# Row sums of the adjacency: adding the tiles on GpSimd and VectorE, or forming them on TensorE with a stationary column of ones

## What was changed

GpSimd's twelve additions and VectorE's three are gone. While a tile J of the transposed adjacency is used in layer 0, TensorE also multiplies it by a stationary column of ones, four products of 512 columns into row 0 of `psB`, ahead of that tile's four aggregate products. After the last tile ScalarE copies the 2048 sums, which lie along one row, to SBUF (`sum_row`). The first projection waits for that copy, since it writes the same banks. Sixteen products with one contraction row each turn the row into the layout with one node per partition, now between the projections of chunks 0 and 1.

```diff
-JADD = 13
-        acc_rows = parts0[:, 0:2, :].rearrange("p q n -> p (q n)").bitcast(F32)
+        sum_row = parts0[0:1, 0:2, :].rearrange("p q n -> p (q n)").bitcast(F32)
...
# GpSimd
-            pl.wait_ge(s_adjT[0], 16)
-            for J in range(1, JADD):
-                pl.wait_ge(s_adjT[J], 16)
-                if J > 1:
-                    pl.wait_ge(s_accrow, J - 1)
-                pl.tensor_tensor(acc_rows, adjT_sb[:, 0, :] if J == 1 else acc_rows, adjT_sb[:, J, :], ALU.add).then_inc(s_accrow, 1)
...
# ScalarE
+            def copy_sums():
+                act.wait_ge(s_sumrow, 1)
+                for h in range(H):
+                    act.activation(sum_row[:, h * HW:(h + 1) * HW], psB[h][0:1, :], ACT.Copy).then_inc(s_sumrowc, 1)
...
+                if l == 0:
+                    copy_sums()
                 copy_Y(l, 0)
...
# VectorE, behind pack(0) to pack(2)
-            u = U[:, :, :].rearrange("p t d -> p (t d)")
-            for J in range(JADD + 1, T):
-                dve.wait_ge(s_adjT[J - 1], 16)
-                dve.wait_ge(s_adjT[J], 16)
-                link(nc.vector.tensor_tensor(u, adjT_sb[:, JADD, :] if J == JADD + 1 else u, adjT_sb[:, J, :], ALU.add))
-            dve.wait_ge(s_accrow, JADD - 1)
-            nc.vector.tensor_tensor(acc_rows, acc_rows, u, ALU.add).then_inc(s_accall, 1)
-            dve.wait_ge(s_accall, 1)
...
# TensorE, in aggregate(l), for each tile J
+                    if l == 0:
+                        for c in range(NC):
+                            ins = mm(psB[c // 2][0:1, c % 2 * CW:(c % 2 + 1) * CW], ones_col[:, :],
+                                     adjT_sb[:, J, c * CW:(c + 1) * CW], J == 0, J == T - 1)
+                        if J == T - 1:
+                            ins.then_inc(s_sumrow, 1)
...
# TensorE, in project(l, c)
                 if k == 0:
                     pe.wait_ge(s_w, N_W)
+                    pe.wait_ge(s_sumrowc, H)
...
-                    if l == 0 and c == 1:
-                        pe.wait_ge(s_accall, 1)
+                    if l == 0 and c == 0:
                         for t in range(T):
-                            ins = mm(psS[1][:, t:t + 1], acc_rows[:, t * P:(t + 1) * P], ones_col[:, :])
+                            ins = mm(psS[1][:, t:t + 1], sum_row[:, t * P:(t + 1) * P], ones_col[0:1, :])
                         ins.then_inc(s_rs, 1)
```

More of the change, by code:

```diff
@@ L176, in build @@
         s_adjT = [sem(f"adjT_landed{J}") for J in range(T)]
-        s_accrow = sem("adjT_tile_added")
-        s_accall = sem("adjT_added_up")
+        s_sumrow = sem("row_sums_along_a_row")
+        s_sumrowc = sem("row_sums_copied")
         s_zfree = sem("Z_bank_read")
```

## The program it belongs to

```python
# x: 2048 x 128, adj: 2048 x 2048, about 1% nonzero, float32
x = layernorm(x + relu(adj @ (x @ kernel) + bias))                      # layer 0
r = sum(adj, axis=1)
d = rsqrt(r + 1e-6)
x = layernorm(x + (d[:,None] * (adj + I) * d[None,:]) @ (x @ weight))    # layer 1
x = layernorm(x + x @ W_self + (adj @ x / clip(r, 1)) @ W_neigh)         # layer 2
# layer 3: sum_j adj[i,j] * gelu(s[i] + d[j] + msg_b), an update, gelu, two layernorms
```

## Where the time went without the edit

| | |
|---|---|
| median of 3 runs | 838.26 us (834.28 to 840.88) |
| profiled execution, its time | 838.01 us |
| its span | 836.2 us |
| PE busy | 639.1 us (76%) |
| PE weight loads busy | 371.0 us (44%) |
| VectorE (DVE) busy | 688.6 us (82%) |
| ScalarE (ACT) busy | 388.9 us (47%) |
| GpSimd (POOL) busy | 474.1 us (57%) |
| chain that ended last | DVE 45%, PE 30%, POOL 12%, issue 6%, DMA 4%, ACT 3% |

### Profiler output for the unedited kernel

The page is one execution under the profiler, slowest core; times in us unless marked ns, Lnnn a source line. Parts: engine busy times, 40 slices in busy tenths (PEclk is TensorE's granted clock), DMA queues, the critical chain, the costliest instruction groups (busy, mean ns, idle before and its releaser), DMA issues.

```text
span 836.2 us, 8639 instructions
## 1 busy us (share of the span) xinstructions
PE 639.1 (76%) x2387; PEld 371.0 (44%) x2416; DVE 688.6 (82%) x2329; ACT 388.9 (47%) x448; POOL 474.1 (57%) x475
## 2 busy tenths in 40 slices
PE   3994459994999389799765766755799959869883
PEld 1441245443544365455333434433456536446542
DVE  4999987999999999688647898999988676787763
ACT  3010103610364033787544574746677646666622
POOL 4995001420142007777777777757677777777760
PEclk9997556997799696899998786978899979979987
DMA  9960100321032111415163727324235343445530
GB/s 341 420 281 25 51 0 1 101 76 50 1 114 87 51 55 54 154 50 52 49 42 73 88 53 102 51 43 51 44 54 51 51 60 55 53 66 52 46 64 18
DMA packets 24379, 65.48 MB, mean 78 GB/s; under 512 B 7541, under 2 KB 12794, under 8 KB 20362
## 3 DMA queue, kind: packets, MB, share of 16 engines
q0 software_dynamic: 13472, 28.40, 24.5%
q1 hardware_dynamic: 8832, 31.53, 10.0%
q10 hardware_dynamic: 2026, 4.98, 1.7%
HBM read 62.72 MB, written 2.10 MB: 78 GB/s over the span
## 4 chain that ended last, share of the span: by engine, by line
DVE 45%; PE 30%; POOL 12%; issue 6%; DMA 4%; ACT 3%; PEldq 0%; DVEq 0%; POOLq 0%; SPq 0%; ACTq 0%
PE ps L808 19%; DVE cjunk L649 13%; POOL adjT_sb L402 12%; PE psB L808 11%; DVE cpos L629 8%; DVE cand L626 7%; DMA adjT_sb<-msg_dst_rows,jslot 3%; DVE bn L575 2%; DVE keys L639 2%; DVE adjT_sb L735 2%; DVE cwork L641 1%; DVE X L587 1%; DMA X<-in_x 1%; DVE cwork L633 1%; DVE ckey L636 1%
## 5 line engine op out<-in xcount | busy, mean ns | idle before, releaser
L402 POOL DMA_INDIRECT adjT_sb<-msg_dst_rows,jslot x385 | 377.3, 980 | 175.1 <-issue 113.4
L735 DVE SCALAR_TENSOR_TENSOR adjT_sb<-adjT_sb,psB 128x1024 f32<-128x1024 f32 x192 | 226.8, 1218 | 91.0 <-PE psB L808 79.8
L521 ACT ACTIVATE adjT_sb<-adjT_sb 128x1024 f32<-128x1024 f32 x192 | 217.8, 1146 | 113.4 <-DVE adjT_sb L735 113.4
L808 PE MATMUL ps<-adjT_sb,ident 128*128 128x512 f32 (+3 forms) x408 | 192.0, 589 | 20.6 <-DMA adjT_sb<-msg_dst_rows,jslot 20.5
L808 PE MATMUL ps<-adjT_sb 128*128 128x128 f32 (+1 forms) x770 | 111.5, 290 | 74.5 <-DVE adjT_sb L744 53.5
L808 PEld LDWEIGHTS ps<-adjT_sb 128*128 128x128 f32 x770 | 108.1, 204 | 123.9 <-issue 63.9
L808 PE MATMUL ps<-adjT_sb,X 128*128 128x512 f32 x256 | 115.1, 611 | 14.4 <-DMA adjT_sb<-in_adjT 14.4
L649 DVE SCALAR_TENSOR_TENSOR cjunk<-ckey,keys,cand 128x64 f32<-128x64 f32 (+1 forms) x385 | 117.8, 372 | 0.6
L808 PEld LDWEIGHTS ps<-adjT_sb,ident 128*128 128x128 f32 x408 | 78.7, 199 | 88.1 <-issue 41.7
L808 PE MATMUL psB<-parts,sel_bf 128*128 128x512 bf16 x355 | 102.6, 404 | 9.6 <-ACT adjT_sb L540 3.8
L373 POOL TENSOR_TENSOR xs<-xs,parts 128x1024 f32<-128x1024 f32 x6 | 12.8, 2126 | 136.4 <-ACT parts L456 136.4
(11 more groups left out here) (116 smaller groups left out, 537.9 us busy)
## 6 DMA issues: line engine op xcount, KB each, us to landing
adjT_sb<-in_adjT SPq DMA_DIRECT2D x16, 1024.0 KB, 7.7
pack_in<-in_adj SPq DMA_DIRECT2D x11, 1024.0 KB, 5.0
adjT_sb<-msg_dst_rows,jslot POOLq DMA_INDIRECT x385, 2.9
pack_in<-in_adj ACTq DMA_DIRECT2D x4, 1024.0 KB, 5.1
xs<-in_adj POOLq DMA_DIRECT2D x24, 128.0 KB, 2.9
msg_dst_rows<-adjT_sb SPq DMA_DIRECT2D x4, 256.0 KB, 2.3
out<-adjT_sb SPq DMA_DIRECT2D x4, 256.0 KB, 3.5
pack_in<-in_adjV ACTq DMA_DIRECT2D x1, 256.0 KB, 2.8
```

Of the source, the lines that this page charges most:

```text
L402: pl.indirect_dma_start(edge[:, g % RING, k, :], None, table, bass.IndirectOffsetOnAxis(ap=jslot[:, FIRST[g] + k:FIRST[g] + k + 1], axis=0 ...
L521: act.activation(gel[:, h, :], dT[:, h * HW:(h + 1) * HW], ACT.Gelu, bias=sT[:, bass.ds(col, 1)] if not isinstance(col, int) else sT[:, co ...
L735: nc.vector.scalar_tensor_tensor(out=junk[:, h, :], in0=gel[:, h, :], scalar=1.0, in1=psB[h][:, :], op0=ALU.mult, op1=ALU.mult, accum_out= ...
L808: return nc.tensor.matmul(out_, l, r, start=start, stop=stop)
```

## A guess before measuring

VectorE bounded this part before; TensorE's layer 0 aggregation was to become the path. 128.5 + 9 + 5 + 4 + 6.3 = 153 us, 11 late; 838.3 + 11 = 849.5 us, between 843 and 855.

## Timing with the edit

The edit cost 3.1% of the run time.

| | before | after |
|---|---|---|
| median | 837.50 us (834.28 to 840.88, 4 runs) | 865.18 us (863.90 to 867.26, 4 runs) |
| ratio, 95% interval | | 1.0314 (1.0278 to 1.0350) |
| profiled execution, span | 838.01 us, 836.2 us | 867.26 us, 865.4 us |
| PE busy | 639.1 us | 698.5 us |
| DVE busy | 688.6 us | 645.5 us |

The kernel became 27.7 us slower. TensorE is busy for 59.4 us more, VectorE for 43.1 us less, GpSimd for 52.5 us less. The first lines come from the groups by form of the kernel after, 0 to 165 us (busy, mean ns | idle before); they answer to the earlier trace rows.

What follows compares the result with a forecast made beforehand.

Steps and rivals of the forecast that it cites:

- The main cause: Layer 0 aggregation: 64 added products of 512 moving columns take another 55 to 58 us on TensorE and become the path.
- The balance up to the next pack: Behind layer 0's aggregates: the norms end near 153 us instead of 141.5, 11 us late, moving the kernel's end equally.
- One stationary column costs as much as 128: Sum products in layer 0: priced like the aggregate products, since the moving columns are the same; 55 to 58 us added.
- The way to a faster kernel that was named: One-column products at half the price: aggregation ends near 101 us, norms at 125, kernel 822 us; faster by over 1%: 0.1.
- Aggregation ends at 127 to 130 us: End of layer 0's aggregates on TensorE with the sum products added, instead of 72 us.
- All at the full clock: TensorE behind the aggregates: projection 2.8 us, row sums 3.5, projection 2.8; the second chunk reaches VectorE after 9 us.
- 9 us of VectorE: VectorE before the norms end: about 5 us for moments, scaling terms and chunk 0, then 4 us for chunk 2.
- Half of the times: Layer 0 projections and row sums: full clock halves earlier times, a projection taking 2.8 us instead of about 5.6.
- What GpSimd's additions cost: Removed 49.7 us of GpSimd, costly only where it slowed VectorE's packs; VectorE ready at 110 us at latest, perhaps 80.
- The rest: Later aggregates have slack beneath the packs and add nothing; ScalarE's two copies fit under the last aggregate products.

## Looking back

### Why the prediction was wrong

**The main cause, which was forecast and holds.** The direction was right and the size was not: 11 us slower were forecast. The kernel is 27.7 us slower because TensorE was given 64 more float32 products with 512 moving columns in the one stage where it then is the longest engine. With 60 of the 64 left out the kernel took 806.7 us instead of 865.2, and its aggregates ended at 77.0 us instead of 134.1. TensorE had about 44 us in this stage between the end of the aggregates (72.2 us) and the row sums for which it waited until 116.6, and 11.6 of them went to the first two projections; the sum products took 16 x 3.52 = 56.3.

**The balance up to the next pack.** The next pack starts 25.4 us later (166.98 against 141.59 us), where the forecast had 11. Of this 17.5 us are the aggregates ending at 134.1 where VectorE's additions had ended at 116.6. Another 9.1 us are the first two projections (3.3 and 5.8 us): before, they ran between 95.8 and 107.4 us, while TensorE had nothing else to do; now they stand on the path. The row-sum products became 1.0 us shorter. That sums to 25.6. The profiled execution shows some more behind it: the following pack is 27.3 us late (194.90 against 167.62 us), since a VectorE instruction that takes 0.34 us elsewhere fell under a GpSimd subtraction and took 2.22. The delay is still 27.0 us right behind the norms of layer 2 (330.83 against 303.79 us); the spans of the two profiled executions differ by 29.2, and the last 2 us are not explained. The medians differ by 27.7. (The forecast's total was 838.3 + 11.3 = 849.6 us, written as 838.3 + 11 = 849.5.)

**One stationary column costs as much as 128: right.** 3.52 us for the four sum products of a tile, 3.63 for its four aggregate products. The way to a faster kernel that was named, a one-column product at half the price, did not happen.

**"Aggregation ends at 127 to 130 us": too early by 4 to 7 us.** The forecast took the old start and duration and added the old duration once more. The first tile was used 2.3 us later (16.66 against 14.40 us); in three other kernels without GpSimd's additions it was 0.7 to 1.3 later. The forecast did not ask what GpSimd does once it is free: it issues its own four loads at 7.6 us instead of 73.1, while the tiles land. That they delay the tile fits all six profiles, and no run separates it. Alternating the two kinds of products costs 7.15 us per tile. Products of one kind in a row take 0.43 us per record (128 of them in 55.1 us, in the kernel that forms the sums of one tile only), 6.88 for the same sixteen: 0.27 us more per tile, 4.3 in all. Why is not shown.

**"All at the full clock", the step that failed.** The forecast let the projections and row-sum products behind the aggregates run in half of the times of before, when the clock granted was 0.50. Its only ground was that TensorE works without a break ahead of them. The granted clock was 1.00 for the first projection and fell to 0.50 during the one-row products, with TensorE shown busy throughout. It came back to 1.00 only with the 512-column products of the next layer. Two runs bear on it. With one product in place of the sixteen one-row products the clock still fell, and the kernel took 858.6 us. With twenty 512-column products set between the narrow ones it stayed at 1.00, and the narrow work took about 18.0 us instead of 26.5. So wide products hold the clock; what it is in the narrow ones that lets it fall, the runs do not separate. The forecast had the second chunk reach VectorE 9 us after the aggregates and the next pack start 24.3 us after them; it took 14.9 and 32.9 us, as two more projections of 5.8 us each set the pace behind the second chunk, where the forecast had 9 us of VectorE. That is 8.6 of the 14.2 us by which the next pack was misplaced (166.98 against 152.8), the late aggregates are the other 5.6. The Trainium skill, "TensorE: Matmul & The Clock Gate", section "HAM oscillation — how this bites in real kernels", describes the fall with gaps in which TensorE idles; here it fell without any gap.

**"Half of the times": wrong even at the full clock.** The forecast took a projection for about 5.6 us at the half clock and 2.8 at the full one. It is 5.8 at half (123.53 to 129.31 us in the kernel before) and was 3.3 at full: its pairs of a one-row bias product and a 128-row product start 0.42 us apart per source product. In layer 2, where all products of the projection have 128 rows, they start 0.22 us apart at the same clock. The sixteen row-sum products would take about 4.7 us at full clock, not 3.5 (an estimate, the 18.0 us less four projections of 3.3). With 3.3 + 4.7 + 3.3 = 11.3 us in place of 9, some 2.3 of the 8.6 us come from these prices and some 6.3 from the clock, again an estimate.

**What GpSimd's additions cost: more than the forecast weighed, and not collected.** They slowed VectorE's two-operand instructions: sixteen of 64 columns took 24.6 us beside them and 3.4 without. Put back into the kernel that forms the sums of one tile only, they cost 23.0 us (829.7 against 806.7 us). The Trainium skill, "SBUF — State Buffer", section "Who interferes with whom", says that a VectorE instruction with two SBUF inputs contends with a GpSimd instruction that reads SBUF, and calls the ports that they share an exclusive lock. The trace agrees: five of the sixteen took 4.5 us, the length of one addition on GpSimd, and eleven 0.27 or 0.28. VectorE's packs did end at 72 us instead of 109.6, and then it waited 65.5 us for TensorE. The gain is real and lies idle.

**The rest held.** The later layers carried the delay through: the projections of the next layer started at 221.6 us and VectorE reached them at 234.2 (before: 195.6 and 207.0). ScalarE's copies fitted under the last aggregate products.

### What to carry to other kernels

Before moving work to an engine that looks idle, compare its slack in that very stage with the price of the work by that engine's own rows, and list what ran in that slack already: here two projections lost their hiding place as well. Ask too what the engine that is relieved will do earlier: here GpSimd's loads moved from 73.1 to 7.6 us, in among the tiles that TensorE waits for. A reduction by a column of ones costs a full pass of moving columns however few columns are stationary. Do not carry TensorE's full clock from wide products into a run of narrow ones that follows, even when there is no gap between them.

### What the runs showed of the hardware

- The granted clock fell from 1.00 to 0.50 with TensorE busy throughout, in three kernels of this study, each time behind the wide aggregates: twice during the one-row, one-column products and once during the second projection. With 512-column products set between them it did not.
- Alternating one-row and 128-row float32 products costs 0.42 us each at the full clock and 0.72 at half; 128-row ones alone cost 0.22 at the full clock.
- Sixteen products with one contraction row and one moving column take 5.96 us, partly at half clock, and with 128 rows 6.99 at half clock. A record with one moving column so takes 5.96 / 32 = 0.19 us, one with 512 columns 0.43: the price hardly follows the columns.
- A weight load of one column took 85 ns and one of 128 columns 189 ns on average; both hide beneath the 512-column products.
- Beside GpSimd's additions of 4.5 us each, five of the sixteen 64-column instructions with two inputs in VectorE's first pack took 4.5 us, the other eleven 0.27 or 0.28, as without the additions. A later one of 0.34 us took 2.22 beside a GpSimd subtraction of 2.12.
